# Batching the RMS-norm chain of K over four head groups and sharing one staging buffer in the weight quantiser

**Trace summary.** How to read it: one execution, slowest core, us unless ns; L and a number is a source line. 1 busy time by engine, 2 the same in 40 slices (tenths; PEclk the granted TensorE clock), 3 DMA queues, 4 the chain that set the end, 5 groups by cost and what they waited for, 6 DMA issues and landing times.

```text
span 4033.1 us, 29371 instructions; the slowest of 8 cores (3999.4 to 4033.1 us)
## 1 busy us (share of the span) xinstructions
PE 1655.5 (41%) x8824; PEld 577.2 (14%) x8824; DVE 1414.4 (35%) x2405; ACT 893.4 (22%) x844; POOL 18.7 (0%) x54
## 2 busy tenths in 40 slices
PE   1201112220144343444553555365629346562934
PEld 0000001000011110000000000032214112221411
DVE  1453554444455533122013000335142522514252
ACT  1202102210000032534662666211001001100100
POOL 1000000000000000000000000000000000000000
PEclk9855555555565555555555555587869687785968
DMA  5445353223400001000001000141224024122402
GB/s 119 147 162 184 148 177 80 68 60 121 127 11 0 0 11 42 1 16 27 1 1 42 1 1 1 44 144 45 73 91 128 25 78 140 51 71 94 128 22 81
DMA packets 140960, 278.20 MB, mean 69 GB/s; under 512 B 7944, under 2 KB 106504, under 8 KB 134664
## 3 DMA queue, kind: packets, MB, share of 16 engines
q1 hardware_dynamic: 107256, 192.96, 14.7%
q10 hardware_dynamic: 24320, 67.12, 4.9%
q0 software_dynamic: 9232, 16.25, 2.6%
HBM read 250.61 MB, written 41.94 MB: 73 GB/s over the span
## 4 chain that ended last, share of the span: by engine, by line
PE 22%; DVE 14%; ACT 14%; DMA 7%; issue 5%; DVEq 1%; ACTq 0%; SPq 0%
ACT PTb L721 7%; ACT PT L721 7%; PE ps_f L1026 6%; PE ps_f L1032 6%; PE ps_sc L702 4%; DMA wdbuf<-scr_d 4%; PE ps_f L1113 4%; DMA xo_t<-xo 2%; DVE xsc L1056 2%; PE ps_tf L922 1%; DVE den_sb L787 1%; DVE hbuf L1068 1%; DVE hbuf L1072 1%; DVE hq L1076 1%; DMA x1f<-scr_x 1%
## 5 line engine op out<-in xcount | busy, mean ns | idle before, releaser
L702 PE MATMUL ps_sc<-qn,khat 32*128 32x512 bf16 (+3 forms) x1280 | 176.6, 533 | 383.1 <-ACT PT L721 203.6
L721 ACT ACTIVATE PT<-ps_sc,negMb 128x2048 bf16<-128x2048 f32 (+3 forms) x160 | 273.9, 1712 | 236.0 <-PE ps_sc L702 235.7
L721 ACT ACTIVATE PTb<-ps_sc,negMb 128x2048 bf16<-128x2048 f32 (+3 forms) x160 | 273.9, 1712 | 146.5 <-PE ps_sc L702 146.5
L1113 PE MATMUL ps_f<-wdbuf,hqT 128*128 128x512 bf16 x1024 | 258.7, 403 | 97.5 <-DMA wdbuf<-scr_d 73.4
L1026 PE MATMUL ps_f<-wgbuf,xqT 128*128 128x512 bf16 x1024 | 248.2, 386 | 115.6 <-DMA wubuf<-scr_u 114.7
L729 DVE TENSOR_TENSOR PT<-PT,maskD 128x512 bf16<-128x512 bf16 x64 | 27.3, 426 | 652.0 <-ACT PT L721 652.0
L1032 PE MATMUL ps_f<-wubuf,xqT 128*128 128x512 bf16 x1024 | 243.4, 381 | 0.0
L1046 DVE SCALAR_TENSOR_TENSOR hbuf<-ps_f,xsc,gate_s 128x512 f32<-128x512 f32 x128 | 96.1, 751 | 395.1 <-ACT gate_s L1040 395.1
L922 PE MATMUL ps_tf<-ident,hq 128*128 128x128 bf16 x512 | 71.6, 302 | 229.9 <-DVE hq L1076 214.9
L1040 ACT ACTIVATE gate_s<-ps_f,xsc 128x512 f32<-128x512 f32 x128 | 87.9, 687 | 344.8 <-PE ps_f L1032 344.8
L353 PE MATMUL ps_tr<-ident,xst 128*128 128x128 bf16 x384 | 52.2, 304 | 269.6 <-DVE xTc L29 179.4
(11 more groups left out here) (222 smaller groups left out, 2310.3 us busy)
## 6 DMA issues: line engine op xcount, KB each, us to landing
wgbuf<-scr_g SPq DMA_DIRECT2D x32, 1024.0 KB, 6.2
wubuf<-scr_u SPq DMA_DIRECT2D x32, 1024.0 KB, 8.8
wfbuf<-wgT SPq DMA_DIRECT2D x8, 2048.0 KB, 10.2
wfbuf<-wgT ACTq DMA_DIRECT2D x8, 2048.0 KB, 8.5
wfbuf<-wuT SPq DMA_DIRECT2D x8, 2048.0 KB, 13.3
wfbuf<-wuT ACTq DMA_DIRECT2D x8, 2048.0 KB, 10.0
wfbuf<-wdT SPq DMA_DIRECT2D x32, 512.0 KB, 3.8
wfbuf<-wdT ACTq DMA_DIRECT2D x32, 512.0 KB, 4.0
```

Of the source, the lines that this page charges most:

```text
L702: e.matmul(ps_sc[:, j * 512 + stc:j * 512 + 512], khat[32 * j:32 * j + 32, gi * T + sc * 128: gi * T + sc * 128 + 128], qn[32 * j:32 * j + 32,
L721: mk_exp = P.emit(s, lambda e, stc=stc, pp=pp: e.activation(PTr[pp][:, :, stc:512], PSr[:, :, stc:512], AF.Exp, bias=negMb[:, 0:1]), waits ...
L1113: e.matmul(ps_f[:, ((2 + i4) % 4) * 512: ((2 + i4) % 4) * 512 + 512], hqT[:, i4 * INNER + io * 128: i4 * INNER + io * 128 + 128], wdbuf[bi ...
```

**Old kernel.**

| | us |
|---|---|
| median of 3 runs (lowest, highest) | 4036.45 (4033.36, 4037.3) |
| the profiled execution | 4034.69 |
| its span, slowest core (core 5) | 4033.1 |
| busy over the span: PE, DVE, ACT | 1655.5, 1414.4, 893.4 |
| 140 to 300 us: PE, DVE, ACT busy | 23.27, 86.30, 13.69 |
| 1000 to 1100 us: PE, DVE, ACT busy | 9.91, 42.95, 2.34 |

**Reference program.**

```python
def rms_norm(x, g):
    rms = jnp.sqrt(jnp.mean(x * x, axis=-1, keepdims=True) + EPS)
    return g * (x / rms)
kv = x @ Wkv                                   # LAT = 128
k = (kv @ Wk).reshape(b, t, H, ROPE)...        # 16 heads of 32, t = 4096
k = rms_norm(k, k_g)
v_c = (kv @ Wv).reshape(b, t, H, HD - ROPE)...
...
def _weight_quant(w):                          # w_gate, w_up, w_down: 4096 x 1024 each
    scale = 1.0 / jnp.clip(jnp.mean(jnp.abs(w)), 1e-05)
    wq = jnp.clip(jnp.round(w * scale), -1.0, 1.0) / scale
```

**Modification.** In the K loop the four head groups now pass through three loops. The first projects, squares and writes each group's sum of squares into rows 32*hc to 32*hc+3 of one tile of 128 partitions. The chain of Ln, Exp and DVE instructions then runs once for each chunk, on 128x512. The second loop broadcasts with four selection matrices that GpSimd builds at the start, scales and updates the maximum; the third makes V. The copy from krbuf to krall is gone. The two float32 staging buffers of the weight generator are now one, so a load waits for both outstanding stores, and in the second pass also for all the DVE work emitted before it. One generator step is emitted after each group in each loop and after the chain: 14 to a chunk, where there were 9. Left out below are the size of a scratch tile and the Q projection, where only the names of three scratch tiles change.

```diff
@@ -127,6 +127,8 @@
         qsel23 = sb("qsel23", [128, 4], BF16)
         onesf = sb("onesf", [128, 128], F32)
         bcsel = sb("bcsel", [128, 128], BF16)
+        bch = [sb("bch0", [128, 128], BF16), sb("bch1", [128, 128], BF16),
+               sb("bch2", [128, 128], BF16), sb("bch3", [128, 128], BF16)]
         qg8 = sb("qg8", [128, 1], F32)
         kg4 = sb("kg4_sb", [128, 1], F32)
         hflag = sb("hflag_sb", [128, 1], F32)
@@ -174,17 +176,18 @@
                         b1("xst1", [128, 4 * D], BF16)]
                 xTc2 = [b1("xTc0", [128, 8 * 512], BF16),
                         b1("xTc1", [128, 8 * 512], BF16)]
-                krbuf = b1("krbuf", [128, 512], BF16)
                 kr2buf = b1("kr2buf", [128, 512], BF16)
                 krall = b1("krall", [128, 4 * 512], BF16)
                 vtbuf = b1("vtbuf", [128, 512], BF16)
                 qfull = b1("qfull", [128, 512], BF16)
                 q2buf = b1("q2buf", [128, 2 * 512], BF16)
-                rkc = b1("rkc", [4, 512], F32)
-                rkh = b1("rkh", [4, 512], BF16)
-                rkl = b1("rkl", [4, 512], BF16)
-                wfbuf = [b1("wfbuf0", [128, INNER], F32),
-                         b1("wfbuf1", [128, INNER], F32)]
+                chainb = b1("chainb", [128, 512], F32)
+                chain2 = b1("chain2", [128, 512], F32)
+                rkfull = b1("rkfull", [128, 512], F32)
+                chainh = b1("chainh", [128, 512], BF16)
+                chainl = b1("chainl", [128, 512], BF16)
+                wfbuf_s = b1("wfbuf_s", [128, INNER], F32)
+                wfbuf = [wfbuf_s, wfbuf_s]
                 wqbuf_s = b1("wqbuf_s", [128, INNER], BF16)
                 wqbuf = [wqbuf_s, wqbuf_s]
 
@@ -234,12 +237,21 @@
                     _gchain(lambda e: e.memset(c127[:], 127.0))
                     _gchain(lambda e: e.memset(kmax2[:], 0.0))
                     _gchain(lambda e: e.memset(qmax2[:], 0.0))
+                    _gchain(lambda e: e.memset(chainb[:], 1.0))
                     _gchain(lambda e: e.memset(bcsel[:], 1.0))
                     for _j in range(4):
                         _gchain(lambda e, _j=_j: e.affine_select(
                             bcsel[:, 32 * _j:32 * _j + 32], bcsel[:, 32 * _j:32 * _j + 32],
                             [[0, 32]], ALU.is_equal, 0.0, base=-32 * _j,
                             channel_multiplier=1))
+                    for _h in range(4):
+                        _gchain(lambda e, _h=_h: e.memset(bch[_h][:], 1.0))
+                        for _j in range(4):
+                            _gchain(lambda e, _h=_h, _j=_j: e.affine_select(
+                                bch[_h][:, 32 * _j:32 * _j + 32],
+                                bch[_h][:, 32 * _j:32 * _j + 32],
+                                [[0, 32]], ALU.is_equal, 0.0,
+                                base=-(32 * _h + _j), channel_multiplier=1))
                     mk_const = _gprev
                     P.emit(v, lambda e: e.tensor_sub(maskD[:], maskD[:], mtmp[:]),
                            waits=[(qSm, mk_small[1]), (cG, mk_const[1])])
@@ -268,10 +280,8 @@
                             for i in range(nt):
                                 bi = i % 2
                                 w = [(cG, mk_z[1])] if i < 2 else []
-                                if dmk[bi] is not None:
-                                    w.append((qP[bi], dmk[bi][1]))
-                                if vmk[bi] is not None:
-                                    w.append((cV, vmk[bi][1]))
+                                w += [(qP[k], dmk[k][1]) for k in range(2) if dmk[k]]
+                                w += [(cV, vmk[k][1]) for k in range(2) if vmk[k]]
                                 mkd = P.emit(y if bi == 0 else "scalar",
                                              lambda e, i=i, bi=bi, src=src, ncols=ncols:
                                              e.dma_start(out=wfbuf[bi][:, 0:ncols],
@@ -303,9 +313,8 @@
                             yield
                             for i in range(nt):
                                 bi = i % 2
-                                w = [(cV, mksc[1])]
-                                if dmk[bi] is not None:
-                                    w.append((qP[bi], dmk[bi][1]))
+                                w = [(cV, cV.v)]
+                                w += [(qP[k], dmk[k][1]) for k in range(2) if dmk[k]]
                                 mkd = P.emit(y if bi == 0 else "scalar",
                                              lambda e, i=i, bi=bi, src=src, ncols=ncols:
                                              e.dma_start(out=wfbuf[bi][:, 0:ncols],
@@ -399,11 +408,8 @@
                         f0_step(1)
                         mk_vread = [mk_kv, None]
                         for hc in range(NHC):
-                            co = hc * T + s0
                             pk = ps_b if hc % 2 == 0 else ps_a
-                            pvp = ps_a if hc % 2 == 0 else ps_b
                             kb = 1 - (hc % 2)
-                            vb = hc % 2
                             w1 = [(cV, mk_kv[1])]
                             if mk_vread[kb] is not None:
                                 w1.append(mk_vread[kb])
@@ -411,55 +417,53 @@
                                 pk[:], wk_sb[:, hc * 128:(hc + 1) * 128],
                                 kvT[:, s0:s0 + 512], start=True, stop=True),
                                 waits=w1, incs=[(cT, 1)])
-                            mk_krc = P.emit(v, lambda e, pk=pk: e.tensor_copy(
-                                krbuf[:], pk[:]), waits=[(cT, mk1[1])], incs=[(cV, 1)])
+                            mk_krc = P.emit(v, lambda e, pk=pk, hc=hc: e.tensor_copy(
+                                krall[:, hc * 512:hc * 512 + 512], pk[:]),
+                                waits=[(cT, mk1[1])], incs=[(cV, 1)])
                             mk_vread[kb] = mk_krc
-                            P.emit(v, lambda e: e.tensor_mul(kr2buf[:], krbuf[:], krbuf[:]))
-                            mk2 = P.emit(v, lambda e, hc=hc: e.tensor_copy(
-                                krall[:, hc * 512:hc * 512 + 512], krbuf[:]),
-                                incs=[(cV, 1)])
-                            if HCPART < 1:
-                                continue
+                            mk2 = P.emit(v, lambda e, hc=hc: e.tensor_mul(
+                                kr2buf[:], krall[:, hc * 512:hc * 512 + 512],
+                                krall[:, hc * 512:hc * 512 + 512]), incs=[(cV, 1)])
                             mk3 = P.emit(t, lambda e: e.matmul(
                                 ps_ss[:], ind4T[:], kr2buf[:], start=True, stop=True),
                                 waits=[(cV, mk2[1])], incs=[(cT, 1)])
-                            P.emit(v, lambda e: e.tensor_scalar(
-                                sm4[:, 0:512], ps_ss[:], 1.0 / 32.0, 1e-6,
-                                ALU.mult, ALU.add), waits=[(cT, mk3[1])], incs=[(cV, 1)])
-                            P.emit(s, lambda e: e.activation(
-                                sm4[:, 512:1024], sm4[:, 0:512], AF.Ln),
-                                waits=[(cV, cV.v)])
-                            mke = P.emit(s, lambda e: e.activation(
-                                sm4[:, 1024:1536], sm4[:, 512:1024], AF.Exp, scale=-0.5),
-                                incs=[(cA, 1)])
-                            P.emit(v, lambda e: e.tensor_mul(
-                                sm4[:, 512:1024], sm4[:, 1024:1536], sm4[:, 1024:1536]),
-                                waits=[(cA, mke[1])])
-                            P.emit(v, lambda e: e.tensor_mul(
-                                sm4[:, 512:1024], sm4[:, 512:1024], sm4[:, 0:512]))
-                            P.emit(v, lambda e: e.tensor_scalar(
-                                sm4[:, 512:1024], sm4[:, 512:1024], -0.5, 1.5,
-                                ALU.mult, ALU.add))
-                            P.emit(v, lambda e: e.tensor_mul(
-                                rkc[:], sm4[:, 1024:1536], sm4[:, 512:1024]))
-                            P.emit(v, lambda e: e.tensor_copy(rkh[:], rkc[:]))
-                            mk4 = P.emit(v, lambda e: e.tensor_sub(
-                                rkl[:], rkc[:], rkh[:]), incs=[(cV, 1)])
-                            if HCPART < 2:
-                                continue
-                            P.emit(t, lambda e: e.matmul(
-                                ps_bc[:], ind4[:], rkh[:],
+                            P.emit(v, lambda e, hc=hc: e.tensor_copy(
+                                chainb[32 * hc:32 * hc + 4, :], ps_ss[:]),
+                                waits=[(cT, mk3[1])], incs=[(cV, 1)])
+                            f0_step(1)
+                        P.emit(v, lambda e: e.tensor_scalar(
+                            chain2[:], chainb[:], 1.0 / 32.0, 1e-6,
```

(56 more changed lines are left out.)

**Outcome.** Slower: a run takes 3.6% more time than it did.

| | us |
|---|---|
| changed kernel, median of 8 runs (lowest, highest) | 4181.18 (4174.54, 4189.73) |
| kernel before, 8 runs on the same chip | 4034.9 (4025.6, 4040.18) |
| ratio after / before | 1.0363, 95% interval 1.035 to 1.0376 |

What follows compares the result with a forecast made beforehand. The prediction took the K and V stage as bound by no engine's rate, but by DVE's one emitted order and its waits. 288 us added less 145 removed gave +143, about 4180 us, range 4100 to 4245.

Steps and rivals of the forecast that it cites:

- first pass, gate and up: K and V stage: of loads of 8.5 us or more, about 5.5 show, 16 times, 88 us added.
- second pass, gate and up: All loads exposed, about 10 us each: 5 more for 8 of gate, 10 more for 8 of up, 120 us.
- down, both passes: 64 steps on down, loads of 4 us: about 0.8 more in first pass, 1.6 in second, 75 us added.
- later start, selection matrices: Kernel start: the selection matrices delay it by 5 us.
- chain once a chunk, copy gone: K chain: 25.7 us a chunk becomes 9.1; with the dropped copy 18 us a chunk saved, 145 over eight.
- The removed term: K and V stage: the saving from the batched K chain and dropped copy, 145 us over eight chunks.
- The way in which the kernel could have come out faster: Weight loads land fast enough and K pieces cover them, so the 145 us win: about 3980 us; faster 0.08.

Runs made afterwards that it cites:

- the chain alone: Changed kernel with two staging buffers and the waits of before, keeping batched chain, three loops and 14 steps: 3874.45 us, ratio 0.9606 to the kernel before.

**Why the prediction was right.**

The change does two things that pull against each other, and the larger one wins. The main cause of the slowdown is that the loads of the weight slices no longer run under other work: each waits for the work before it, and DVE, which goes through one emitted order, then waits for the load. In the trace, DVE's waits for slices in the two passes rise by 302 us, or 291 less 11 us of waits for stores that are gone. With the one buffer and its waits put into the kernel before, and its K loops left as they were, the time rose by 331 us (4361.48 against 4030.29). The batched K chain with its 14 steps a chunk, two buffers and their old waits saved 156 us (3874.45).

The forecast was 4180 us, 288 added less 145 removed; measured were 4181.18. Its steps, against DVE's waits in the two traces:

| step | forecast us | trace us |
|---|---|---|
| first pass, gate and up: the load waits for the previous sum and only 3 to 5 us of K work covers it | +88 | +77 |
| second pass, gate and up: load behind the store and behind all DVE work | +120 | +121 |
| down, both passes | +75 | +93 |
| later start, selection matrices | +5 | +9 |
| chain once a chunk, copy gone | -145 | -157 |
| transposes waiting for tokens | none | +14 |

- The 77 is the wait for ACT's sums up to the end of the passes over gate and up, 157.9 us against 80.8. The 121 is (85.6 + 79.5) less (31.4 + 12.5). The 93 is 46 in the first pass (81.9 against 35.6), 57 in the second, less 11 of waits for stores (8.3 on down, 2.6 on up) that DVE had before. The terms of the table sum to +157; the stage became 155.7 us longer.
- Over gate and up the second pass came out as forecast in sum only: the forecast took four exposed loads of gate and none of up for the kernel before and gave 40 and 80 us; the trace had three and two, and the waits rose by 54 and 67.
- Down was under-sized, most in its first pass: 0.8 us a slice were forecast for the 32, and 1.4 were measured.
- The chain was priced as depending on its 512 columns and not on its partitions. That held: 0.69 us for a tensor-tensor instruction on 128x512, 0.68 on 4x512. The removed term was 12 us too small. The trace has 90.5 us less busy time, 40.5 less waiting for ACT's Ln and Exp, 9 less for the broadcast matmuls (43.2 to 34.1), and about 17 for 168 instructions fewer at some 0.1 us between two. The 9 us make most of the 12: the forecast did not count them.
- One cost was not seen: the load of the second chunk's tokens waits for every store emitted so far. Before, nothing had been stored at that point. With 14 steps a chunk five slices had been, and the row of GpSimd, which issues that load, reads

```profile
286.22 0.75 POOL L382 DMA_DIRECT2D xst<-x  x1 [219.04 <-DMA scr_g<-wqbuf_s]
```

  behind which DVE waited 14.94 us at 296.29. In all, DVE waited 72.0 to 74.0 us for transposes in the four kernels with 14 steps a chunk and 60.2 and 58.7 in the two with 9. That this wait for stores makes the difference is not shown: no kernel with 14 steps and without it was run.
- That the forecast of the whole came within about 1 us is partly luck. Its steps were off by up to 18 us and their errors cancel in part: they sum to +143, the stage became 155.7 us longer on the cores that were traced, and the rest of the kernel 9.5 shorter.
- The way in which the kernel could have come out faster needed under 5 us to show for each big slice and nothing for the small ones. In the second pass of the changed kernel they waited 10.3 and 4.2 us each.

What the loss consists of was settled by runs, not by the prediction. With one buffer but loads that wait only for the last instruction that reads it, the kernel took 4023.39 us, 0.9984 of the kernel before. So about half of the loss against the chain alone (0.0379 of the time of before, 153 us) came from waits for stores and for unrelated DVE work that the single buffer does not call for; no run parts these two. The other half (0.9984 less 0.9606, 152 us) came from what it does call for: a load cannot run while its predecessor is summed or quantised. With two buffers back and the strong waits kept the kernel took 4179.29 us, so the memory alone gave nothing. The Trainium skill says in "Trainium Kernel Development and Optimization", Best Practices, to double-buffer so that DMA and compute overlap. The runs bear that out only where the waits let a load start ahead of its use: the same two buffers gave 3874.45 us with the waits of before and 4179.29 with the strong ones.

**What to carry to other kernels.**

When work that is fed by loads is interleaved into an in-order engine's stream, ask of each load which instruction it waits for and how much work lies between its issue and its first reader. The time from issue to landing less that work, times the number of loads, is the cost. A buffer that is taken away to pay for another gain is priced so, and its reuse wait should name the last reader of that buffer and nothing else: here that alone was worth 153 us (ratio 1.0363 to 0.9984). Price the two halves of such a change separately: here the good half fits beside both buffers and takes 3874.45 us, so it is better shipped alone.

**What the runs showed of the hardware.**

Medians from issue to landing, of the changed kernel and then of the one with the batched chain, two buffers and the waits of before (queue, count, KB each, us):

```profile
wfbuf_s<-wgT SPq DMA_DIRECT2D x8, 2048.0 KB, 8.5
wfbuf_s<-wgT ACTq DMA_DIRECT2D x8, 2048.0 KB, 8.6
wfbuf_s<-wuT SPq DMA_DIRECT2D x8, 2048.0 KB, 8.1
...
wfbuf_s<-wdT SPq DMA_DIRECT2D x32, 512.0 KB, 3.6
```
```profile
wfbuf<-wgT SPq DMA_DIRECT2D x8, 2048.0 KB, 11.7
wfbuf<-wgT ACTq DMA_DIRECT2D x8, 2048.0 KB, 12.3
```

A 2 MB load that has no other weight load or store of its core beside it lands in 8.1 to 8.6 us. With the waits of before, where they may run beside each other, the loads of gate took 11.7 and 12.3 us in place of 8.5 and 8.6, about 40% more. With two buffers and the strong waits they took 8.3 and 8.4, so it is the waits and not the second buffer that change this. Still, with the overlap the kernel is 305 us faster (3874.45 against 4179.29), as most of the time of a load is no longer waited for. The 2 MB and 512 KB loads differ by 1.57 MB and by 4.5 to 5.0 us (8.1 to 8.6 less 3.6), an estimate of 315 to 350 GB/s and a fixed part of some 2 us. The Trainium skill ("DMA: Bandwidth & Descriptors", Specifications) states about 358 GB/s of HBM for a core. The estimate lies somewhat below that, and no run here tests the limit itself.
